# Moving a query projection, a key cast and a mix between the first attention and the first masked pass

## The chip, the cores and the metric

One core of a Trainium2 chip runs the whole kernel. The metric is the device time in microseconds (us); the figure before is the median of three runs. TensorE is called PE (PEld for its weight loads), VectorE DVE, ScalarE ACT, GpSimd POOL, SyncE SP.

## The reference, cut to what matters

A decoder of two layers: each step adds its result to `x` and normalises the rows.

```python
x = _layernorm(x + _L0_attn_ref(x, ...))            # "first attention"
x = _layernorm(x + _L0_xattn_ref(x, ctx_1024, ctx_1024, mask, key_padding, Wq, Wk, Wv, Wo))
x = ...                                              # FFN, causal attention, cross attention, MoE

# _L0_attn_ref: every row attends over its own 16 heads
scores = einsum('bshd,bsgd->bshg', q, k) / 4
context = einsum('bshg,bsgd->bshd', softmax(scores), v)
# _L0_xattn_ref, 16 heads of 16
qh = apply_rope(heads(q @ Wq.T), sin, cos); kh = apply_rope(heads(k @ Wk.T), sin, cos)
scores = qh kh / 4 + attn_mask; scores = where(key_padding, -1e9, scores)
```

There are two batches of 512 rows of `x` and 1024 rows of context, 256 wide. The second step is computed batch by batch: the "first pass" is its attention for batch 0.

## The kernel before

**Tiles of the first attention.** The 1024 rows are 8 tiles of 128 (NT = 8; i counts them; tiles 0 to 3 are batch 0). For each tile DVE multiplies queries and keys (line 251, 4096 wide), sums (1524), subtracts the maximum (1529), ACT exponentiates (1184), DVE multiplies by the values (259), PE sums that over the heads (`mix_sum`). One tile later DVE divides the sum (`normed_mix`, 1516), PE turns it (`mixed_turned`, 637), ACT copies it (`turned_att`), PE projects it (`mixed_projected`), and DVE adds it to X and takes the row moments (`residual`, 1484 to 1490). After four tiles `ln_step` writes the variances (1503), POOL takes the power (`rstd_half`, 1945), DVE normalises the rows (`ln_rows`, 1496).

**Work beside it.** The context's keys are projected in column blocks (`context_k`), four of batch 0 in the loop, four of batch 1 behind it; values in `context_v`. A key block goes ACT copy, swap of neighbouring rows by DMA, rotation on POOL (1934 to 1940), then a split of each fp32 number into three bf16 parts: ACT copies the first (`k0_part0`), POOL subtracts (1922), ACT copies the second (`k0_part1`), POOL subtracts (1928), SP stores the parts (`store_k0`). The queries of batch 0 are two blocks (`q0_projected`): ACT copies out (`q0_in`, 1177), SP swaps (481, 482), POOL multiplies by the sine (1972), DVE rotates (`q0_rope`, 1547 and 1549) and splits (`part_rest` 1554, `part2` 1559) with ACT in between (`part0`, `part1`).

**Mask.** The mask is loaded by SP (426) into memory that the value copies free. Four tiles of it are made: 0 and 1 on POOL (341, 343, 344), 2 and 3 on DVE (343, 344).

**Order.** Every engine runs its instructions in the order in which they are written, and semaphores join them. After the loop PE does `mix_sum(7)`, `mixed_turned(7)`, `mixed_projected(7)`, `context_k(4)` to `(7)`, the turning of the normed tiles 4 to 7 (747), `q0_projected(2)` and `(3)`, and then the first pass's scores. The scores also need the stored parts, loaded back by SP (`first_heads`, 403).

Of the kernel before, what the change touches and what calls it, by code (L numbers as in the profile page):

```python
# [22 lines left out]
NT = T // P  # L23
# [8 lines left out]
QT = S // P  # L32
# [19 lines left out]
def build(nc, t, out):  # L52
    ctx = ExitStack()
    with ctx:
# [84 lines left out]
        padv = [R1[:, 7168:8192], wq0[:].rearrange("p c s n -> p (c s n)")]  # L139
# [34 lines left out]
        def sg(name):  # L174
            if name not in S_:
                S_[name] = sem(name)
            return S_[name]
# [46 lines left out]
        def of_norm(eng, name, k, v):  # L224

            if v > 0:
                eng.wait_ge(sg(name), NT * k + v)
# [196 lines left out]
        def _(sp):  # L424
# [61 lines left out]
            def store_k0(n):  # L486
                m, c = n % KC, n // KC
                sp.wait_ge(sg("part_last"), n + 1)
                store(kpart(n), part_stored[n % 2], k0_parts, PART_K, m, c)

            for n in range(3):
                swap(n + 1, "k0", raw_k[(n + 1) % 2], "k0_swapped")
                store_k0(n)
            for n in range(2):
                swap(n, "q0", raw_q[n], f"q0_swapped{n}")
            sp.wait_ge(sg("k0_roped"), 4)
            sp.wait_ge(sg("v0_copied"), NC)
            load(maskraw, t["attn_mask"].rearrange("(t p) n -> p t n", p=P), "masks")
            store_k0(3)
            for n in range(2):  # L500
                sp.wait_ge(sg("part_last"), 4 + n + 1)
                store(qpart(n, 4), batch_stored[0], q0_parts, PART_Q, n, 0)
# [81 lines left out]
        def _(pe):  # L584
# [13 lines left out]
            def qkv(i):  # L598
                wait(pe, sg("qkv_copied"), i)
                if i == 1:  # L600
                    pe.wait_ge(loaded["stage_b"], 64)
                for n in range(2):
                    o = ps[n][:, 0:384]
                    for c in range(KC):
                        mm(o, xT[:, c, i * P:i * P + P], wqkv0[:, c, n * 384:n * 384 + 384], c == 0, False)
                    b = slice(n * 384, n * 384 + 384)
                    if i == 0:

                        m = mm(o, ones[0:1, :], first_bias[:, b], False, True)
                    else:  # L610
                        m = mm(o, ones_rows, bias_rows[:, b], False, True)
                m.then_inc(sg("qkv_ready"), 1)
# [74 lines left out]
            def q0_projected(n):  # L687
                m_, c_ = n % KC, n // KC
                wait(pe, sg("q0_copied"), n - 1)
                for c in range(KC):  # L690
                    m = mm(ps[2 + n % 2][:], wq0[:, c, 0, m_ * P:m_ * P + P], xT[:, c, c_ * 512:c_ * 512 + 512],
                           c == 0, c == KC - 1)
                m.then_inc(sg("q0_ready"), 1)

            qkv(0)
            for i in range(NT):
                if i == 1:
                    pe.wait_ge(loaded["misc"], 48)
                if i >= 1:
                    mix_sum(i - 1)  # L700
                if i + 1 < NT:
                    qkv(i + 1)
                if i >= 1:
                    mixed_turned(i - 1)
                if i % 2 == 0:
                    context_k(i // 2)
                if i >= 1:
                    mixed_projected(i - 1)
                if i == 6:
                    pe.wait_ge(sg("k0_copied"), 3)  # L710
                    first_rows_turned()
                if i == 7:
                    pe.wait_ge(loaded["qk0"], 32)
                    pe.wait_ge(sg("k0_copied"), 4)
                    of_norm(pe, "xT_copied", 0, QT)
                    q0_projected(0)
                    q0_projected(1)
                context_v(i)
            mix_sum(NT - 1)
            mixed_turned(NT - 1)  # L720
# [389 lines left out]
        def _(act):  # L1110
            ca = [0]
            link = chain(act, ch_s, ca)
# [20 lines left out]
            def k0_part1(n):  # L1133
                act.wait_ge(sg("part_rest"), n + 1)
                copy(kpart(n)[:, 1, :], work[1]).then_inc(sg("part_second"), 1)
# [43 lines left out]

            qkv_in(0)  # L1180
            for i in range(NT):
                act.wait_ge(sg("score_sub"), i + 1)
                wait(act, sg("prod2_ready"), i)
                act.activation(esc, ssc, ACT.Exp, scale=0.25).then_inc(sg("score_exp"), 1)  # L1184
                if i >= 2 and i % 2 == 0:
                    k0_part1(i // 2 - 1)
                if i + 1 < NT:
                    qkv_in(i + 1)
                if i >= 1:
                    turned_att(act, copy, i - 1, "0")  # L1190

                n = i // 2
                if i % 2 == 0:
                    act.wait_ge(sg("k0_ready"), n + 1)
                    wait(act, sg("k0_roped"), n - 1)
                    copy(raw_k[n % 2][0], ps[2 + n % 2][:]).then_inc(sg("k0_copied"), 1)
                if i == 6:
                    first_xT_out()
                if i == 7:
                    q0_in(0)  # L1200
                    q0_in(1)
                for s in range(2):
                    tile = 2 * i + s
                    act.wait_ge(sg("v0_ready"), tile + 1)
                    copy(v0[:, tile, :], ps[4 + s][:, 0:D]).then_inc(sg("v0_copied"), 1)
                if i % 2:
                    k0_part0(n)
            k0_part1(3)
            for n in range(2):
                act.wait_ge(sg("q0_roped"), n + 1)  # L1210
                part0(n, 4)
# [244 lines left out]
        def _(dve):  # L1456
# [56 lines left out]
            def normed_mix(i):  # L1513
                dve.wait_ge(sg("mix_sum"), i + 1)
                a = att[:, i, :].rearrange("p (h d) -> p h d", h=H)
                link(TT(a, ps[6][:, 256:512].rearrange("p (h d) -> p h d", h=H), col(mden[i % 2], HD), ALU.mult))
                dve.nop().then_inc(sg("mixed"), 1)
# [33 lines left out]
            def part_rest(n, base):  # L1551

                dve.wait_ge(sg("part_first"), base + n + 1)
                TT(work[2 + n % 2], chunk_in(n, base), qpart(n, base)[:, 0, :], ALU.subtract).then_inc(sg("part_rest"), 1)  # L1554

            def part2(n, base):

                dve.wait_ge(sg("part_second"), base + n + 1)
                TT(qpart(n, base)[:, 2, :], work[2 + n % 2], qpart(n, base)[:, 1, :], ALU.subtract).then_inc(sg("part_last"), 1)  # L1559
# [2 lines left out]
            part_rest(0, 4)  # L1562
            q0_rope(1)
            part2(0, 4)
            part_rest(1, 4)
            part2(1, 4)
            normed_mix(NT - 1)
            dve.wait_ge(sg("padv"), 1)
            mask_tile(dve, link, 0, 2)
            residual(NT - 1, 0, ps[6][:, 0:D], sg("y0"), NT, "0")  # L1570
            ln_step(0, NT - 1)
            mask_tile(dve, link, 0, 3)
            dve.nop().then_inc(sg("mask"), 1)

# [333 lines left out]
        def _(pool):  # L1908
# [63 lines left out]
                TT(raw_q[n][1], raw_q[n][1], cs[:, 1, 0:512], ALU.mult).then_inc(sg("q0_sined"), 1)  # L1972
            pool.wait_ge(sg("prod2_ready"), NT)
            mask_tile(pool, link, 0, 0)
            mask_tile(pool, link, 0, 1)
            pool.nop().then_inc(sg("mask"), 1)
            rstd_half(0, 1)

            def late_rope(n):

# [207 lines left out]
```

## Time and profile before

| | |
|---|---|
| median of 3 runs | 872.09 us (871.25 to 872.1) |
| the profiled execution | 871.78 us |
| its span in the trace | 869.7 us |
| PE busy | 768.0 us (88%) |
| DVE busy | 681.7 us (78%) |
| ACT busy | 473.4 us (54%) |
| POOL busy | 260.3 us (30%) |

The span is what the trace covers; the execution's own time has 2.1 us more around it. Busy shares are averages over stages with different limits, and the change lies in one short stage, between about 138 and 195 us from the span's start. There the waits in order of time count.

### The profile page before, as it was taken

Reading aid. Unit: us, or ns where it says so; the run is one execution under the profiler, and the core shown is the slowest. Engines: PE = TensorE matmul, PEld = TensorE weight load, DVE = VectorE, ACT = ScalarE, POOL = GpSimd, SP = SyncE. Lnnn points to the kernel's source line nnn. Section 1 sums busy time; section 2 is a strip of 40 time slices with the busy share of each in tenths; the row PEclk is TensorE's granted clock in tenths of the full one; section 3 lists DMA queues with packets and bytes.
Section 4 is the critical chain, followed back from the end, with each engine's and each line's share of the span. In section 5 each row is a group of like instructions: output and inputs, shape, how many; then the busy total and the mean of one; then the engine's idle time right before and its main releaser. Section 6 shows DMA issues by size and latency. Waiting matters only on the chain.

```text
span 869.7 us, 14164 instructions
## 1 busy us (share of the span) xinstructions
PE 768.0 (88%) x4576; PEld 514.2 (59%) x4576; DVE 681.7 (78%) x1336; ACT 473.4 (54%) x836; POOL 260.3 (30%) x242
## 2 busy tenths in 40 slices
PE   5978876678999999899999799999799899899985
PEld 3656655435555556555555545677467677567874
DVE  5999999569898989999986746975599998634566
ACT  1111112228787888787886439561589888322222
POOL 0534606443364580004400064621000100000045
PEclk7999999879999999999999999999999999999998
DMA  7310101531222225001110410031652122000340
GB/s 256 129 48 1 48 1 48 193 124 46 72 83 94 76 64 163 28 32 36 39 29 2 145 49 0 1 96 51 208 174 65 57 62 71 1 1 1 97 129 31
DMA packets 50397, 62.05 MB, mean 71 GB/s; under 512 B 4886, under 2 KB 42186, under 8 KB 50088
## 3 DMA queue, kind: packets, MB, share of 16 engines
q1 hardware_dynamic: 49288, 60.04, 21.1%
q0 software_dynamic: 768, 1.34, 0.4%
q8 instruction: 28, 0.46, 0.2%
q14 instruction: 25, 0.20, 0.1%
q10 hardware_dynamic: 288, 0.00, 0.0%
HBM read 39.05 MB, written 19.95 MB: 68 GB/s over the span
## 4 chain that ended last, share of the span: by engine, by line
PE 65%; DVE 21%; ACT 7%; issue 5%; POOL 2%; DMA 1%; POOLq 0%; ACTq 0%; DVEq 0%
PE psum L586 42%; PE psum L802 17%; DVE R L251 4%; DVE R L1524 4%; DVE R L259 4%; PE psum L829 3%; ACT R L1115 3%; ACT R L1232 2%; PE psum L1022 1%; ACT xT_s L1115 1%; DVE R L1559 1%; DVE stats L1489 1%; POOL slot_in L2110 1%; DVE work L1554 1%; PE psum L747 1%
## 5 line engine op out<-in xcount | busy, mean ns | idle before, releaser
L1232 ACT ACTIVATE R<-R,negm 128x1024 f32<-128x1024 f32 (+4 forms) x256 | 211.9, 852 | 25.8 <-DVE negm L1596 12.5
L802 PE MATMUL psum<-ident_s,R 128*128 128x128 f32 x1344 | 192.0, 275 | 22.7 <-ACT R L1115 13.7
L1115 ACT ACTIVATE R<-psum 128x512 f32<-128x512 f32 (+3 forms) x281 | 144.2, 518 | 101.4 <-PE psum L586 53.5
L802 PEld LDWEIGHTS psum<-ident_s,R 128*128 128x128 f32 x1344 | 153.6, 141 | 70.8 <-ACT R L1232 33.4
L1609 DVE COPY R<-psum 128x512 f32<-128x512 f32 (+1 forms) x192 | 122.7, 639 | 3.4 <-PE psum L802 3.2
L586 PE MATMUL psum<-qks 96*128 96x512 bf16 (+3 forms) x384 | 115.2, 356 | 1.6 <-DVE negm L1599 0.9
L2042 POOL COPY vst<-R 128x128 f32<-128x128 f32 (+2 forms) x64 | 18.3, 288 | 288.0 <-PE psum L586 223.2
L1599 DVE CUSTOM_DVE_ANT_0 R<-psum,R 128x1024 f32<-128x1024 f32 x64 | 77.9, 1220 | 20.3 <-issue 11.7
L586 PE MATMUL psum<-R,vst 128*32 128x512 f32 (+3 forms) x896 | 92.0, 496 | 0.0
L586 PEld LDWEIGHTS psum<-qks 96*128 96x128 bf16 x384 | 32.4, 98 | 57.2 <-DVE negm L1599 51.7
L586 PE MATMUL psum<-R,ident_s 128*128 128x256 f32 x256 | 58.7, 389 | 8.2 <-DVEq L1485 8.0
L1596 DVE CUSTOM_DVE_ANT_0 R<-psum,causal_s 128x128 f32<-128x128 f32 (+3 forms) x128 | 59.4, 484 | 7.9 <-issue 6.8
L586 PEld LDWEIGHTS psum<-R,ident_s 128*128 128x128 f32 x256 | 49.4, 195 | 17.2 <-DVE R L259 9.9
L1945 POOL TENSOR_TENSOR rstd<-small 128x4 f32<-128x4 f32 x12 | 16.4, 1370 | 137.1 <-DVE small L1503 137.1
L1115 ACT ACTIVATE work<-psum 128x512 f32<-128x512 f32 x64 | 37.8, 591 | 31.8 <-PE psum L586 31.8
L1184 ACT ACTIVATE R<-R 128x256 f32<-128x256 f32 x8 | 3.3, 416 | 93.9 <-DVE R L1529 93.9
L1599 DVE CUSTOM_DVE_ANT_0 R<-psum,cs 128x1024 f32<-128x1024 f32 x32 | 39.0, 1218 | 6.0 <-issue 5.9
L1599 DVE CUSTOM_DVE_ANT_0 R<-psum,xT_s 128x1024 f32<-128x1024 f32 x32 | 39.2, 1224 | 5.8 <-issue 3.6
L586 PE MATMUL psum<-wqkv,xT_s 128*128 128x384 f32 (+1 forms) x96 | 34.0, 486 | 10.5 <-DMA R<-bias_split 9.1
L251 DVE TENSOR_TENSOR R<-R 128x4096 f32<-128x4096 f32 x8 | 39.1, 4883 | 5.0 <-ACT R L1115 4.8
L829 PE MATMUL psum<-ident_s,work 128*128 128x128 f32 x256 | 40.1, 279 | 0.1
L1682 DVE TENSOR_REDUCE small<-R 128x1 f32<-128x1024 f32 x24 | 29.3, 1220 | 12.4 <-ACT R L1115 11.8
(288 smaller groups left out, 1306.0 us busy)
## 6 DMA issues: line engine op xcount, KB each, us to landing
qks<-q_parts SPq DMA_DIRECT2D x64, 96.0 KB
qks<-k_parts SPq DMA_DIRECT2D x32, 192.0 KB
R<-in_W SPq DMA_DIRECT2D x2, 2048.0 KB, 8.2
qks<-k_parts SPq DMA_DIRECT2D x32, 96.0 KB
q_parts<-R SPq DMA_DIRECT2D x7, 384.0 KB, 3.1
R<-in_ctxT SPq DMA_DIRECT2D x1, 2048.0 KB, 9.4
R<-in_attn_mask SPq DMA_DIRECT2D x1, 2048.0 KB, 8.6
q_parts<-R SPq DMA_DIRECT2D x7, 256.0 KB, 3.4
```

The source lines that it names most:

```text
L251: return eng.tensor_tensor(prodA.rearrange("p (h g d) -> p h g d", h=H, g=H)[:, h0:h1], q[:, h0:h1].unsqueeze(2).broadcast_to([P, n, H, HD ...
L259: return eng.tensor_tensor(prodB.rearrange("p (g h d) -> p g h d", g=H, h=H)[:, :, h0:h1], esc.rearrange("p (h g) -> p g h", h=H)[:, :, h0 ...
L586: return pe.matmul(o, l, r, start=a, stop=z, skip_group_check=True)
L802: m = pe.transpose(ps[bank][:, k * P:k * P + P], prob_of(p, j)[:, (k0 + k) * P:(k0 + k) * P + P], ident[:])
L829: m = pe.transpose(ps[7][:, q * P:q * P + P], otT[:, q * P:q * P + P], ident[:])
L1115: return act.activation(o, i, ACT.Copy)
L1232: act.activation(prob_of(p, j)[:, 0:w], tneg[j % 4][:, 0:w], ACT.Exp, bias=negm[:, j % 4:j % 4 + 1], scale=-1.0).then_inc(sg("exped"), 1)
L1524: link(dve.tensor_reduce(ssc, prodA.rearrange("p (n d) -> p n d", d=HD), AX, ALU.add))
L1596: m = dve.tensor_tensor_reduce(tneg[j % 4][:, 0:w], ps[b0][:, 0:w], mk, 1.0, HUGE, ALU.add, ALU.min, negm[:, j % 4:j % 4 + 1])
L1599: m = dve.tensor_tensor_reduce(tneg[j % 4], score_pair[j % 2], mk, 1.0, HUGE, ALU.add, ALU.min, negm[:, j % 4:j % 4 + 1])
L1609: dve.tensor_copy(pT[j // 4][:, k0:k0 + nk, (j % 4) * P:(j % 4) * P + P], ps[bank][:, 0:nk * P].rearrange("p (k q) -> p k q", k=nk))\
L1682: return dve.tensor_reduce(scl(c), src, AX, ALU.max, apply_absolute_value=True)
```

## The change

Five moves; no operation is added or taken away.

- PE: for i = 7, `q0_projected(0)` and `(1)` stand behind `mix_sum(6)` and ahead of `mixed_turned(6)`, in the place where the other turns of the loop project the next tile. They stood ahead of `context_v(7)`.
- ACT: both copies of the key block 3 stand ahead of tile 7's exponential. They stood behind the query and value copies. SP stores this block ahead of the query swaps and the mask load, no longer behind them.
- DVE: `normed_mix(7)` stands between the second parts of the two query blocks, no longer behind both.
- DVE: mask tile 2 stands behind tile 7's variances, no longer ahead of tile 7's residual.
- POOL: the second `rstd_half` stands between mask tiles 0 and 1, no longer behind both.

```diff
             for n in range(3):
                 swap(n + 1, "k0", raw_k[(n + 1) % 2], "k0_swapped")
                 store_k0(n)
+            store_k0(3)
             for n in range(2):
                 swap(n, "q0", raw_q[n], f"q0_swapped{n}")
...
             load(maskraw, t["attn_mask"].rearrange("(t p) n -> p t n", p=P), "masks")
-            store_k0(3)
...
                 if i + 1 < NT:
                     qkv(i + 1)
+                else:
+                    pe.wait_ge(loaded["qk0"], 32)
+                    pe.wait_ge(sg("k0_copied"), 4)
+                    of_norm(pe, "xT_copied", 0, QT)
+                    q0_projected(0)
+                    q0_projected(1)
                 if i >= 1:
                     mixed_turned(i - 1)
...
-                if i == 7:
-                    pe.wait_ge(loaded["qk0"], 32)
-                    pe.wait_ge(sg("k0_copied"), 4)
-                    of_norm(pe, "xT_copied", 0, QT)
-                    q0_projected(0)
-                    q0_projected(1)
                 context_v(i)
...
             for i in range(NT):
+                if i == NT - 1:
+                    k0_part0(3)
+                    k0_part1(3)
                 act.wait_ge(sg("score_sub"), i + 1)
...
-                if i % 2:
+                if i % 2 and i < NT - 1:
                     k0_part0(n)
-            k0_part1(3)
...
             part2(0, 4)
+            normed_mix(NT - 1)
             part_rest(1, 4)
             part2(1, 4)
-            normed_mix(NT - 1)
-            dve.wait_ge(sg("padv"), 1)
-            mask_tile(dve, link, 0, 2)
             residual(NT - 1, 0, ps[6][:, 0:D], sg("y0"), NT, "0")
-            ln_step(0, NT - 1)
+
+            def masked_between():
+                dve.wait_ge(sg("padv"), 1)
+                mask_tile(dve, link, 0, 2)
+
+            ln_step(0, NT - 1, masked_between)
...
             mask_tile(pool, link, 0, 0)
+            rstd_half(0, 1)
             mask_tile(pool, link, 0, 1)
             pool.nop().then_inc(sg("mask"), 1)
-            rstd_half(0, 1)
```

ACT in the last turn of the loop, before (`work0` and `work1` are the rotated key block and its rest, R4 the query copies, R1 the query parts):

```order
L1115 ACTIVATE R2<-psum 128x256 [waits v0_ready] x2
L1184 ACTIVATE R2<-R2 128x256 [waits prod2_ready,score_sub]
L1115 ACTIVATE attT<-psum 128x256 [waits y0,aT_ready]
L1177 ACTIVATE R4<-psum 128x512 [waits q0_ready] x2
L1115 ACTIVATE R2<-psum 128x256 [waits v0_ready] x2
L1115 ACTIVATE qks<-work0 128x512 [waits k0_roped,part_stored1]
L1115 ACTIVATE qks<-work1 128x512 [waits part_rest]
L1115 ACTIVATE R1<-upT 128x512 [waits q0_roped]
```

and in the changed kernel:

```order
L1115 ACTIVATE R2<-psum 128x256 [waits v0_ready] x2
L1115 ACTIVATE qks<-work0 128x512 [waits k0_roped,part_stored1]
L1115 ACTIVATE qks<-work1 128x512 [waits part_rest]
L1187 ACTIVATE R2<-R2 128x256 [waits prod2_ready,score_sub]
L1115 ACTIVATE attT<-psum 128x256 [waits y0,aT_ready]
L1177 ACTIVATE R4<-psum 128x512 [waits q0_ready] x2
L1115 ACTIVATE R2<-psum 128x256 [waits v0_ready] x2
L1115 ACTIVATE R1<-upT 128x512 [waits q0_roped]
```

The two key copies went from behind the value copies to ahead of the exponential.

DVE behind the loop, before (`work2` and `work3` are the rests of the two query blocks):

```order
L1559 TENSOR_TENSOR R1<-work2,R1 128x512 [waits part_second]
L1554 TENSOR_TENSOR work3<-upT,R1 128x512 [waits part_first]
L1559 TENSOR_TENSOR R1<-work3,R1 128x512 [waits part_second]
L1516 TENSOR_TENSOR att<-psum,small 128x256 [waits mix_sum]
L343 TENSOR_TENSOR R2<-R4,keyok 128x1024 [waits ch_v,ld_masks,padv]
L344 TENSOR_TENSOR R2<-R1,R2 128x1024 [waits ch_v]
L1484 TENSOR_TENSOR X<-X,psum 128x256 [waits y0,ch_v]
L1489 BN_STATS stats<-X 128x6 [waits ch_v]
L1490 BN_AGGR mv<-stats 128x2 [waits ch_v]
L1503 TENSOR_SCALAR small<-mv 128x4 [waits ch_v]
L1496 TENSOR_SCALAR X<-X,mv,rstd 128x256 [waits rstd_ready]
```

and in the changed kernel (its lines are numbered two higher):

```order
L1561 TENSOR_TENSOR R1<-work2,R1 128x512 [waits part_second]
L1518 TENSOR_TENSOR att<-psum,small 128x256 [waits mix_sum]
L1556 TENSOR_TENSOR work3<-upT,R1 128x512 [waits ch_v,part_first]
L1561 TENSOR_TENSOR R1<-work3,R1 128x512 [waits part_second]
L1486 TENSOR_TENSOR X<-X,psum 128x256 [waits y0]
L1491 BN_STATS stats<-X 128x6 [waits ch_v]
L1492 BN_AGGR mv<-stats 128x2 [waits ch_v]
L1505 TENSOR_SCALAR small<-mv 128x4 [waits ch_v]
L343 TENSOR_TENSOR R2<-R4,keyok 128x1024 [waits ld_masks,padv]
L344 TENSOR_TENSOR R2<-R1,R2 128x1024 [waits ch_v]
L1498 TENSOR_SCALAR X<-X,mv,rstd 128x256 [waits rstd_ready,ch_v]
```

The mix went two instructions up, and the mask's two went from ahead of the residual to between the variances and the rows.

POOL behind its key blocks, before:

```order
L1972 TENSOR_TENSOR R4<-R4,cs 128x512 [waits q0_swapped1]
L341 TENSOR_SCALAR R1<-keyok 128x1024 [waits ld_masks,prod2_ready]
L343 TENSOR_TENSOR R2<-R4,keyok 128x1024 [waits ch_p]
L344 TENSOR_TENSOR R2<-R1,R2 128x1024 [waits ch_p]
L343 TENSOR_TENSOR R2<-R4,keyok 128x1024 [waits ch_p]
L344 TENSOR_TENSOR R2<-R1,R2 128x1024 [waits ch_p]
L1945 TENSOR_TENSOR rstd<-small 128x4 [waits ch_p,var_ready]
```

and in the changed kernel:

```order
L1977 TENSOR_TENSOR R4<-R4,cs 128x512 [waits q0_swapped1]
L341 TENSOR_SCALAR R1<-keyok 128x1024 [waits ld_masks,prod2_ready]
L343 TENSOR_TENSOR R2<-R4,keyok 128x1024 [waits ch_p]
L344 TENSOR_TENSOR R2<-R1,R2 128x1024 [waits ch_p]
L1950 TENSOR_TENSOR rstd<-small 128x4 [waits var_ready,ch_p]
L343 TENSOR_TENSOR R2<-R4,keyok 128x1024
L344 TENSOR_TENSOR R2<-R1,R2 128x1024 [waits ch_p]
```

The power now waits for the variances between the two mask tiles.

## Rows read from the trace of the kernel before

**Rows 1.** The chain that ended last, 145 to 195: start, length, engine, what.

```profile
150.67 8.86 PE psum L586 x21
...
164.90 1.68 DVE upT L1549
...
177.17 0.39 ACT attT L1115
...
177.61 10.75 PE psum L586 x21
...
190.56 3.71 PE psum L586 x8
...
194.95 0.62 PE psum L586 x2
```

**Rows 2.** Stages: length; busy PE, PEld, DVE, ACT, POOL; clock granted; DMA share, GB/s.

```profile
166.40:176.40 10.00, 0.02 (x1) 0.00 (x0) 8.51 (x8) 2.52 (x4) 7.16 (x4) 0.64 0.59 197
176.40:183.00 6.60, 6.08 (x11) 3.18 (x12) 6.24 (x4) 0.38 (x1) 4.79 (x2) 0.50 0.43 141
...
195.00:320.00 125.00, 116.79 (x852) 71.83 (x853) 111.54 (x239) 103.02 (x131) 64.34 (x65) 1.00 0.23 75
```

**Rows 3.** Timeline, PE: start, length, line, operation, tiles, count, [idle before <-releaser].

```profile
137.86 7.14 PE L586 MATMUL psum<-R,ident_s 128*128 128x256 f32 x32 [0.21 <-DVEq L1485]
148.98 0.69 PE L637 MATMUL psum<-ident_s,att 128*128 128x128 f32 x2 [3.98 <-DVEq L1517]
152.75 5.04 PE L586 MATMUL psum<-xT_s,wq 128*128 128x512 f32 x8
```

**Rows 4.** Timeline: key block 3 on POOL, tile 7's subtraction and product on DVE.

```profile
145.16 1.16 POOL L1940 TENSOR_TENSOR work<-work,keyok 128x512 f32<-128x512 f32 x1
...
149.47 0.43 DVE L1529 TENSOR_TENSOR R<-R,small 128x256 f32<-128x256 f32 x1
...
151.12 4.42 DVE L259 TENSOR_TENSOR R<-R 128x4096 f32<-128x4096 f32 x1
...
160.53 1.15 POOL L1922 TENSOR_TENSOR work<-work,qks 128x512 f32<-128x512 f32 x1 [14.21 <-ACT qks L1115]
```

**Rows 5.** Timeline: operations of POOL and DVE that overlap.

```profile
131.77 1.15 POOL L1928 TENSOR_TENSOR qks<-work,qks 128x512 bf16<-128x512 f32 x1 [12.95 <-ACT qks L1115]
131.94 5.25 DVE L259 TENSOR_TENSOR R<-R 128x4096 f32<-128x4096 f32 x1
...
175.53 2.45 POOL L343 TENSOR_TENSOR R<-R,keyok 128x1024 f32<-128x1024 f32 x1
175.92 0.41 DVE L1516 TENSOR_TENSOR att<-psum,small 128x256 f32<-128x256 f32 x1
```

**Rows 6.** SP's DMAs, 133 to 162: KB, us to landing; the mask's issue and first use.

```profile
k_parts<-qks SPq DMA_DIRECT2D x1, 384.0 KB, 2.8
...
R<-R SPq DMA_DIRECT2D x4, 128.0 KB, 2.5
...
160.18 0.52 SPq L426 DMA_DIRECT2D R<-in_attn_mask  x1
...
168.90 1.29 POOL L341 TENSOR_SCALAR R<-keyok 128x1024 f32<-128x1024 bf16 x1 [2.88 <-DMA R<-in_attn_mask]
```

**Rows 7.** Timeline: an ACT copy and a DVE step of the query split.

```profile
166.60 0.63 ACT L1115 ACTIVATE R<-upT 128x512 bf16<-128x512 f32 x1 [4.26 <-DVE upT L1549]
...
168.59 0.69 DVE L1549 TENSOR_TENSOR upT<-upT,R 128x512 f32<-128x512 f32 x1
```

**Rows 8.** Timeline: tile 7's residual, the power, the normed rows, a mask step on DVE.

```profile
182.38 0.42 DVE L1484 TENSOR_TENSOR X<-X,psum 128x256 f32<-128x256 f32 x1
...
183.88 1.03 POOL L1945 TENSOR_TENSOR rstd<-small 128x4 f32<-128x4 f32 x1 [2.61 <-DVE small L1503]
...
184.94 1.39 DVE L1496 TENSOR_SCALAR X<-X,mv,rstd 128x256 f32<-128x256 f32 x4 [1.14 <-POOL rstd L1945]
...
187.62 1.22 DVE L344 TENSOR_TENSOR R<-R 128x1024 f32<-128x1024 f32 x1
```

## The prediction

> **What bounds the kernel now.** I read the stages first: in all of them but one stretch PE is nearly full (116.8 of 125 us in the first pass, [rows 2]). The exception is the joint between the first attention and the first pass: from 166.4 to 176.4 PE does nothing, and the clock granted to it falls to the lower level (0.50, 1.2 GHz, still so from 176.4 to 183.0) [rows 2]. Then I read the chain of waits through that joint [rows 1]. It goes over one PE piece from 150.67 (projection of tile 6, query blocks 0 and 1, values), POOL's tail of key block 3, the query split (first released step: 164.90 to 166.58), the last mix, ACT's copy of it (177.17 to 177.55), a second PE piece (177.61, 10.75 us), the second pair of query blocks (190.56, 3.71 us), and ends in the first scores at 194.95. So whatever lets the copy of the mix end earlier moves the whole first pass, unless another input of that pass is later.
>
> Two covers are empty: PE is idle from 145.00 (137.86 + 7.14) to 148.98 [rows 3], and POOL stands 14.21 us from the rotated key block (145.16 + 1.16 = 146.32) to its next operation, waiting for an ACT copy that the program puts late [rows 4].
>
> **Key block 3.** From 146.32 in the new order: ACT copy 0.63 [rows 7], POOL 1.15 [rows 4], ACT 0.63, POOL 1.15 [rows 5], with a tenth of a microsecond at each handover: the second POOL operation lies at about 149.0 to 150.1. ACT's next work, the exponential, comes only when the subtraction of 149.47 is done, so nothing on ACT is delayed. But that POOL operation overlaps the subtraction. When POOL and DVE both read SBUF at 131.77, DVE's product took 5.25 instead of 4.42 us [rows 4, 5]: it stood until POOL was done at 132.92. An operation that reads PSUM was not held (0.41 us beside a POOL operation at 175.92) [rows 5]. The subtraction has never stood beside POOL, so its bounds are 0 and 150.1 - 149.47 = 0.65; I take 0.65, since it has two SBUF operands as the product of 131.94 has; with 0 the forecast would be 0.65 lower. Tile 7's product then ends at 155.54 (151.12 + 4.42, [rows 4]) + 0.65 = 156.2. The Trainium skill ("SBUF — State Buffer", section "SBUF: two separate sides") says that a DVE operation with two SBUF inputs and a GpSimd operation that reads SBUF exclude each other for the whole instruction; by it the subtraction waits and the sum has the 0.65. The product in [rows 5] agrees with the page; no row shows the subtraction itself.
>
> **Query blocks 0 and 1.** What they wait for on PE (key copy 3, transposed rows) is there before 137.86. Their eight products take 3.71 at the upper level (the same products for the other blocks, [rows 1]), so 145.0 to 148.7, just ahead of the turn at 148.98; at the lower level it was 5.04 [rows 3], which would push that turn by 1.0 us, and this turn is not on the way to 156.2. ACT copies them behind the exponential (150.6) and the copy of tile 6, by about 152.5. SP now has three key stores ahead of the swaps, issued from 150.1 in some 1.8 us; they land 2.8 us after issue, a swap 2.5 [rows 6]. The second swap, issued by 154.2, lands between 156.7 and, if it queues behind the stores' packets, 157.5; the first about a microsecond sooner. DVE's product of tile 7 holds POOL's sine off until 156.2 anyway. Two sine products of some 1.15 each (the same shape, [rows 4]) and DVE's rotations of 0.69 [rows 7] then take turns: the second step of block 0 ends near 160.1, against 166.58 now [rows 1], so 6.5 us earlier. Bounds: 5.5 if the swaps land a microsecond later, 8.2 if nothing collides.
>
> **The mask's load** is issued once the values are copied. Without the query products ahead of them they end near 155 on ACT, so the issue moves from 160.18 to about 155. It took 8.7 us to POOL's first use, with the three key stores inside its time [rows 6]; now those are ahead of it. It lands between 162 and 164; I take 162.5.
>
> **The split.** From 160.1: ACT copy (to 160.8), DVE rest (161.5), rotation of block 1 (162.9), during which the mask lands. POOL's three operations on mask tile 0 (1.29 [rows 6], then 2.45 each [rows 5]) now interleave. The third part of block 0 stands behind the first of them and ends at 164.8. Then DVE comes to the moved mix. That adds a wait: block 1's last two steps, ACT's copies and SP's store are queued behind it. The sum over heads starts when tile 6's residual is added (156.8) and takes 7.1 [rows 3], so it ends at 163.9, before DVE is there; if it took 8.8 at the lower level, the mix would end at 165.9, while block 1's rest has to stand behind POOL's second operation until 167.05 in any case. So the wait costs nothing. The rest ends at 167.7, ACT's second copy at 168.4, and ACT's copy of the mix, still behind it in program order, at 168.75, against 177.55 now: 8.8 us earlier. Of that, 6.5 is the earlier start and 2.3 that the mix no longer follows the last step and that fewer mask operations stand in the split's way.
>
> **From the copy of the mix to the scores** it was 194.95 - 177.55 = 17.4 [rows 1], with PE at the lower level until 183.0 [rows 2]. In the new kernel PE has half a microsecond of turning between 163.9 and 168.8, so I assume the same fall and the same 17.4: scores at 186.15. If the clock stays up, the second PE piece (21 matmuls, 10.75) is about 2.4 us shorter.
>
> **The rows.** What was hidden is now late next. The residual follows the projection (about 171.2), variances 1.5 later (182.38 to 183.88, [rows 8]) at 172.7. Then DVE's mask step (1.22), POOL's power (1.03), DVE's second mask step (1.22), POOL's first step on tile 1 (2.25 without a wait) and the rows (1.39) [rows 5, 8] exclude each other in turn: rows normed from 178.4 to 179.8. PE's piece ends 168.75 + 10.8 = 179.6. The two arrive together, and I add nothing.
>
> **The stores.** The last query part is done near 170.5, was done at 176.0; the loads of the first heads move with it by some 5 us and did not release the scores before, which came from ACT's copy of the queries. They stay about as far ahead of the scores, less 3 us.
>
> **The sum** against the profiled execution: 871.78 - 8.8 = 862.98 (the 0.65 is already in 156.2), since the chain of waits goes through the first scores and on without a break. The profiled execution lies 0.31 under the median of 872.09, so against the median it is 863.3.
>
> **Rivals.** (a) The rows become the bound. POOL wins the exclusion once or twice more: both steps of its tile 1 go ahead of the rows (+2.3), or the split meets one operation more (+2.3), or the mask lands at 164. For it: three of the split's steps stood behind the mask's operations before, and the rows now lie between two. The scores come 2.5 to 5 later: gain 4 to 6.3, time 866 to 868. (b) PE stays at the upper level through the joint, since its work is less interrupted: the gap from 145 to 149 is filled, and what is left behind 163.9 is about 5 us with one turn in it. The PE piece is 2.4 shorter, and if the rows come early too (DVE's two mask steps ahead of POOL), the gain is 11 to 12.5: 859.5 to 861. (c) Slower: the clock. New holes lie in front of the projection (165.3 to 168.8) and, by (a), in front of the turned rows. If PE enters the first pass at the lower level, the pass, in which it is busy 116.8 of 125 us [rows 2], loses up to a microsecond in each. The 8.8 are gone when it stays low for about 9 us of the pass, and beyond that the kernel is slower: at 15 us it is 878. Against it: after the last hole the level was back within the 6.6 us that [rows 2] show, under steady work. The Trainium skill ("TensorE: Matmul & The Clock Gate", section "HAM oscillation — how this bites in real kernels") says that a PE which waits between short pieces of work falls back to half rate again and again; [rows 2] show one such fall here, no run yet a repeated one. (d) No change: the scores then wait for something that did not move, such as the loads of the first heads or the mask for DVE, 8.8 us behind where I put it. The trace names none such, and all of those move with the change. That the change doesn't do what it says would need the query products to wait at 145.0; their inputs are there.
>
> **How the numbers follow.** The forecast has 0.52: a gain of 7.3 to 10.3, 861.8 to 864.8. (a) 0.18, (b) 0.16, (c) 0.08, (d) 0.06. The range reaches over the forecast, most of (a) and nearly all of (b): 859.8 to 867.5. Faster by over 0.2% (1.7 us; about what a measurement of this kernel can tell from no change) is the forecast, (a) and (b): 0.86; within it (d): 0.06; slower (c): 0.08. The predicted time is the likeliest case's, 863.3.
>
> **What would show it.** Right: PE's query products between 145 and 149; POOL's last key step at about 150; the first sine product near 156.2; the copy of the mix near 168.8; scores near 186. The exponential of tile 7 shifted by 0.65 shows the exclusion, and one at its old time that the subtraction isn't held. The rows starting after PE has finished its second piece show (a); a clock of 1.00 from 164 to 180 shows (b); one of 0.50 behind the first scores shows (c); scores that wait for a DMA show (d). What would make it wrong: swaps that land far behind the stores ahead of them, or a mask that lands inside the split's first half.

## The result

The changed kernel took 863.13 us (median of 4 runs, 861.54 to 863.78) against 872.10 before (4 runs): ratio 0.9886, 95% interval 0.9865 to 0.9908. It was forecast at 863.3. The profiled execution took 863.78 us with a span of 862.0.

The chain of waits of the changed kernel through the joint (start, length, engine, what); its line numbers are mostly two higher on DVE and five higher on POOL. It answers to [rows 1]:

```profile
151.19 1.00 DVE R L1531
...
153.40 4.43 DVE R L259
...
158.48 8.85 PE psum L586 x32
...
167.35 0.43 DVE att L1518
...
169.48 2.06 DVE R L1561
...
175.29 4.53 DVE X L1498 x2
...
179.87 0.45 PE psum L747 x2
...
181.76 3.71 PE psum L586 x8
...
186.15 0.62 PE psum L586 x2
```

Three things differ from before. POOL's key tail and PE's products of query blocks 0 and 1 are gone from the chain (those at 181.76 are of blocks 2 and 3, as before). The subtraction of tile 7 (1531) takes 1.00 us, it took 0.43 [rows 4]. And the chain leaves PE's second piece for the normed rows (1498).

In this execution the whole first attention came 1.72 us later (subtraction at 151.19, was 149.47): 0.90 of it from the first loads on (tile 0's product starts at 12.64, was 11.74), the rest ahead of tile 6's product (122.09, was 120.36), before anything that was moved. So I compare lengths. From tile 7's subtraction to the first scores, called the **joint** from here on, it was 45.48 us (149.47 to 194.95) and is 34.96 (151.19 to 186.15): 10.52 shorter. Behind the first scores it was 674.75 and is 675.85: 1.10 longer. With the 1.72 ahead that makes the 7.7 us between the spans (869.7 and 862.0). A second execution of the same kernel has a joint of 35.75 and 675.71 behind it.

The timeline in the changed kernel (answers to [rows 3 to 5] and [rows 8]):

```profile
146.64 3.60 PE L586 MATMUL psum<-xT_s,wq 128*128 128x512 f32 x8
...
150.74 1.16 POOL L1933 TENSOR_TENSOR qks<-work,qks 128x512 bf16<-128x512 f32 x1 [0.74 <-ACT qks L1115]
151.19 0.99 DVE L1531 TENSOR_TENSOR R<-R,small 128x256 f32<-128x256 f32 x1
...
156.81 3.36 POOL L1977 TENSOR_TENSOR R<-R,cs 128x512 f32<-128x512 f32 x2 [4.92 <-DMA R<-R]
...
158.48 8.83 PE L586 MATMUL psum<-R,ident_s 128*128 128x256 f32 x32 [2.56 <-DVEq L1487]
...
164.88 1.04 POOL L341 TENSOR_SCALAR R<-keyok 128x1024 f32<-128x1024 bf16 x1 [4.71 <-DMA R<-in_attn_mask]
...
167.35 0.42 DVE L1518 TENSOR_TENSOR att<-psum,small 128x256 f32<-128x256 f32 x1 [2.59 <-PE psum L586]
...
169.35 0.36 ACT L1115 ACTIVATE attT<-psum 128x256 f32<-128x256 f32 x1
...
169.77 1.13 PE L586 MATMUL psum<-wout,attT 128*128 128x256 f32 x4 [1.44 <-ACT attT L1115]
...
170.85 7.03 PE L586 MATMUL psum<-R,upT 128*128 128x512 f32 x16
...
174.85 2.39 POOL L343 TENSOR_TENSOR R<-R,keyok 128x1024 f32<-128x1024 f32 x1
175.29 5.17 DVE L1498 TENSOR_SCALAR X<-X,mv,rstd 128x256 f32<-128x256 f32 x4
...
177.32 2.35 POOL L344 TENSOR_TENSOR R<-R 128x1024 f32<-128x1024 f32 x1
```

The reader should see here: the query products fill PE's hole; POOL's key tail is done at 151.90; the mix (1518) stood 2.59 us, because the sum over heads took 8.83 us; PE's second piece took 1.13 and 7.03 us; the four rows took 5.17 us instead of 1.39 [rows 8], with POOL's two steps of mask tile 1 in their way. Row by row:

```profile
175.29 2.10 DVE L1498 TENSOR_SCALAR X<-X,mv,rstd 128x256 f32<-128x256 f32 x1
...
177.31 2.50 DVE L1498 TENSOR_SCALAR X<-X,mv,rstd 128x256 f32<-128x256 f32 x1
...
179.74 0.72 DVE L1498 TENSOR_SCALAR X<-X,mv,rstd 128x256 f32<-128x256 f32 x2
```

The first stood until POOL's first step was done (174.85 + 2.39), the second until the second was (177.32 + 2.35); the last two took 0.72 together.

And the clock, as in [rows 2]. The third number from the right is the granted clock; first of the kernel before, then of the changed one:

```profile
149.00:156.00 7.00, 6.00 (x12) 3.26 (x13) 6.36 (x6) 0.69 (x2) 0.00 (x0) 0.53 0.00 0
```

```profile
156.00:164.00 8.00, 5.52 (x18) 4.60 (x19) 6.99 (x9) 1.60 (x3) 3.36 (x2) 0.79 0.82 307
...
169.00:176.00 7.00, 6.23 (x17) 3.17 (x18) 6.24 (x8) 1.91 (x4) 4.99 (x3) 1.00 0.33 112
...
190.00:191.00 1.00, 1.00 (x7) 0.93 (x6) 0.31 (x2) 0.88 (x2) 1.00 (x1) 0.50 0.00 0
```

Taken microsecond by microsecond, the granted clock was below 1.00 twice in this stretch before, from 148 to 156 and from 169 to 183. In the changed kernel it was so twice again, but for a shorter time: from 158 to 163, inside the sum over heads, and from 189 to 193, at the opening of the first pass, behind the scores.

### The profile page after: what moved, and what is told of

Read it like the earlier page. It is cut to its first block, busy times and chain, and to the rows that moved or that the text cites. A ratio compares the mean times of both kernels' runs of the same rounds, so it can differ in the third digit from the quotient of the medians.

```text
span 862.0 us, 14165 instructions
## 1 busy us (share of the span) xinstructions
PE 769.3 (89%) x4576; PEld 516.1 (60%) x4576; DVE 680.9 (79%) x1336; ACT 473.9 (55%) x836; POOL 263.2 (31%) x242
## 4 chain that ended last, share of the span: by engine, by line
PE 64%; DVE 22%; ACT 6%; issue 5%; POOL 1%; DMA 1%; POOLq 0%; SPq 0%; ACTq 0%; DVEq 0%
PE psum L586 40%; PE psum L802 18%; DVE R L251 5%; DVE R L259 4%; DVE R L1526 4%; PE psum L829 3%; ACT R L1115 3%; ACT R L1234 2%; DVE X L1498 1%; PE psum L1022 1%; DVE stats L1491 1%; ACT xT_s L1115 1%; POOL slot_in L2115 1%; PE psum L747 1%; DVE X L1486 1%
## 5 line engine op out<-in xcount | busy, mean ns | idle before, releaser
L1950 POOL TENSOR_TENSOR rstd<-small 128x4 f32<-128x4 f32 x12 | 17.3, 1440 | 136.3 <-DVE small L1505 136.3
L1687 DVE TENSOR_REDUCE small<-R 128x1 f32<-128x1024 f32 x24 | 29.3, 1220 | 12.4 <-ACT R L1115 11.8
```

Source lines behind the costliest of these rows:

```text
L1687: return dve.tensor_reduce(scl(c), src, AX, ALU.max, apply_absolute_value=True)
```

## The experiments

All are measured as a ratio to the kernel before, run beside them, and by the joint in their trace. The table is worked out from those traces: subtraction start, first scores, their difference.

| kernel | median us | ratio (95%) | joint us |
|---|---|---|---|
| before | 872.1 | 1 | 149.47 to 194.95: 45.48 |
| changed | 863.13 | 0.9886 (0.9865 to 0.9908) | 151.19 to 186.15: 34.96 |
| changed again | 863.22 | 0.9885 (0.9864 to 0.9905) | 149.94 to 185.69: 35.75 |
| key block undone | 866.43 | 0.9930 (0.9906 to 0.9954) | 149.83 to 189.61: 39.78 |
| query products undone | 868.41 | 0.9945 (0.9926 to 0.9964) | 149.47 to 189.47: 40.00 |
| mix undone | 863.58 | 0.9904 (0.9878 to 0.9931) | 149.43 to 184.72: 35.29 |
| mask and power undone | 865.92 | 0.9926 (0.9903 to 0.9950) | 150.08 to 188.81: 38.73 |
| key block alone | 869.31 | 0.9944 (0.9922 to 0.9966) | 150.66 to 191.97: 41.31 |
| query products alone | 871.84 | 0.9965 (0.9944 to 0.9986) | 149.80 to 192.02: 42.22 |
| both alone | 863.49 | 0.9880 (0.9843 to 0.9918) | 149.72 to 186.29: 36.57 |
| POOL waits for the rows | 862.37 | 0.9876 (0.9857 to 0.9895) | 149.72 to 182.75: 33.03 |
| sum kept warm | 862.60 | 0.9883 (0.9863 to 0.9904) | 150.22 to 185.92: 35.70 |
| both of these | 862.06 | 0.9871 (0.9851 to 0.9892) | 149.44 to 181.77: 32.33 |

The kernel before had medians of 872.1 to 874.68 in the different sets, so the ratios are what to compare.

### Undoing one part of the change

Key block 3 back in its place (ACT and SP):

```diff
-            store_k0(3)
             for n in range(2):
                 swap(n, "q0", raw_q[n], f"q0_swapped{n}")
...
+            store_k0(3)
...
-                if i == NT - 1:
-                    k0_part0(3)
-                    k0_part1(3)
...
-                if i % 2 and i < NT - 1:
+                if i % 2:
                     k0_part0(n)
+            k0_part1(3)
```

> The changed kernel with one part undone: the copies of key block 3 on ACT are again behind the value copies, and its store on SP again behind the mask's load. Theory (the chain needs both parts, keys and queries): POOL's key tail stands behind DVE's product of tile 7 again, the two sine products start some 3 to 4 us later than the 5.6 us after the subtraction that the changed kernel has, and 2 to 3.5 us of its gain go: 865 to 867 us; from tile 7's subtraction to the first scores 37 to 38.5 us (changed kernel 35.0, before 45.5). Rival (the query projection is the whole gain, the key tail was hidden beside it): 863 us, 35 us.

The query products back ahead of `context_v(7)`:

```diff
-                else:
...
-                    q0_projected(0)
-                    q0_projected(1)
...
+                if i == 7:
...
+                    q0_projected(0)
+                    q0_projected(1)
                 context_v(i)
```

> The changed kernel with one part undone: the products of query blocks 0 and 1 again ahead of the values of tile 7. Theory: the swaps and the sine products come some 3 us later, and the sum over heads ends 1 to 2 us later, though at the upper clock level again; 2 to 4 us of the gain go: 865 to 867 us, 37 to 39 us from the subtraction to the first scores. Rival (the key tail was the whole gain): 863 us, 35 us.

The mix back behind both query blocks:

```diff
             part2(0, 4)
-            normed_mix(NT - 1)
             part_rest(1, 4)
             part2(1, 4)
+            normed_mix(NT - 1)
```

> The changed kernel with one part undone: the last mix again behind both query blocks. What the prediction says: the mix then follows block 1's last step, ACT's copy of it comes 2 to 3 us later, 864.5 to 866 us. Rival, from the trace of the changed kernel: DVE stood 2.59 us in front of the mix, because the sum over heads ran at the lower clock level and ended late; with the mix behind, block 1's last steps fill that wait, the mix starts at the same time, and the time is 862 to 863.3 us, the same or a little less.

Mask tile 2 and the power back:

```diff
+            dve.wait_ge(sg("padv"), 1)
+            mask_tile(dve, link, 0, 2)
             residual(NT - 1, 0, ps[6][:, 0:D], sg("y0"), NT, "0")
-            ln_step(0, NT - 1, masked_between)
+            ln_step(0, NT - 1)
...
-            rstd_half(0, 1)
             mask_tile(pool, link, 0, 1)
             pool.nop().then_inc(sg("mask"), 1)
+            rstd_half(0, 1)
```

> The changed kernel with two parts undone: DVE's mask tile 2 again ahead of the residual of tile 7, and POOL's power again behind its mask tile 1. Theory (the rows are late next and decide): residual and power now stand behind three or four mask steps that exclude each other, the rows end some 2 us later than in the changed kernel, 864.5 to 866 us, 36.5 to 38 us from the subtraction to the first scores. Rival (PE's second piece decides, the rows are hidden): 863 us, 35 us.

Key block and query products each cost something when undone: the joint grows by some 4 to 5 us, and the ratios show a loss too (for the key block the intervals just touch); both rivals fall. The size was set too low for the joint (39.78 and 40.00 where 37 to 39 were expected), and with the query products undone also for the time (868.41, 1.4 above its band). The sine products on POOL, key block undone and then query products undone:

```profile
158.60 1.16 POOL L1931 TENSOR_TENSOR qks<-work,qks 128x512 bf16<-128x512 f32 x1 [0.74 <-ACT qks L1115]
159.71 2.48 POOL L1975 TENSOR_TENSOR R<-R,cs 128x512 f32<-128x512 f32 x2
```

```profile
160.69 3.19 POOL L1977 TENSOR_TENSOR R<-R,cs 128x512 f32<-128x512 f32 x2 [10.53 <-DMA R<-R]
```

In the first they stand right behind POOL's own key tail, in the second POOL waits for the swaps: each strand is the other's next bound. In the first, tile 7's subtraction takes 0.42 us, in the second 0.97, with the key tail beside it.

The mix undone changes nothing that can be told from noise: 0.9904 against 0.9886, with intervals that overlap, and a joint of 35.29. The prediction's 2 to 3 us aren't there, and the rival comes nearer: the mix starts 16.25 us after the subtraction, 16.16 in the changed kernel, and 863.58 us lies 0.3 above the rival's band and 0.9 below the prediction's. But the sum over heads was at the upper level here (7.14 us, ready at 163.85), so the mix stood behind block 1's last step and not behind the sum. PE's second piece came at the lower clock level:

```profile
165.68 0.41 DVE L1518 TENSOR_TENSOR att<-psum,small 128x256 f32<-128x256 f32 x1
...
167.36 2.07 PE L586 MATMUL psum<-wout,attT 128*128 128x256 f32 x4 [0.47 <-ACT attT L1115]
...
169.44 8.67 PE L586 MATMUL psum<-R,upT 128*128 128x512 f32 x16
```

With mask and power undone the residual waits behind mask tile 2 and the power behind POOL's whole mask; rows at 178.79, and PE, idle from its second piece (done at 175.55) until then, does the next products in 6.29 us instead of 3.70:

```profile
175.38 0.42 DVE L1486 TENSOR_TENSOR X<-X,psum 128x256 f32<-128x256 f32 x1
177.72 1.03 POOL L1948 TENSOR_TENSOR rstd<-small 128x4 f32<-128x4 f32 x1 [0.18 <-DVE small L1505]
178.79 1.38 DVE L1498 TENSOR_SCALAR X<-X,mv,rstd 128x256 f32<-128x256 f32 x4 [1.22 <-POOL rstd L1948]
...
181.83 6.29 PE L586 MATMUL psum<-xT_s,wq 128*128 128x512 f32 x8 [0.47 <-ACT xT_s L1115]
```

The theory (rows decide) holds, at 865.92 us inside the stated band; the joint was a little above its own. Mask and power were not undone one by one.

### One part alone, and two

Each is the kernel before with only the parts of the change that are named. The key block alone:

```diff
+            store_k0(3)
...
-            store_k0(3)
...
+                if i == NT - 1:
+                    k0_part0(3)
+                    k0_part1(3)
                 act.wait_ge(sg("score_sub"), i + 1)
...
-                if i % 2:
+                if i % 2 and i < NT - 1:
                     k0_part0(n)
-            k0_part1(3)
```

> The kernel before with the key block alone moved: its two ACT copies ahead of tile 7's exponential and its store ahead of the query swaps. Theory (keys and queries are two strands that both must come before the split; with one alone the other is next): the sine products still wait for swaps of queries that are copied out at 156 to 158, the split starts 3 to 4 us earlier instead of 6.5; 867 to 870 us, 40 to 43 us from tile 7's subtraction to the first scores (before 45.5, changed 35.4). Rival (the key tail was the whole stall): 863 to 865 us.

The query products alone:

```diff
                 if i + 1 < NT:
                     qkv(i + 1)
+                else:
...
+                    q0_projected(0)
+                    q0_projected(1)
...
-                if i == 7:
...
-                    q0_projected(0)
-                    q0_projected(1)
                 context_v(i)
```

> The kernel before with the projection of query blocks 0 and 1 alone moved. Theory: the key tail (ACT, POOL, ACT, POOL behind the value copies) holds the sine products, which start some 3.5 us later than with both moved; 866 to 869 us, 40 to 42 us from the subtraction to the first scores, and the subtraction takes 0.43 us, since no POOL operation stands beside it. Rival (the projection is the whole gain): 863 to 865 us.

Both of these pieces together, and none of the other three moves:

> The changed kernel with the mix, mask tile 2 and the power in their old places: keys and queries alone are moved. Theory (these two give the split its early start; the other three moves only keep the rows from being late): what undoing mask and power cost alone, 2.8 us, and nothing for the mix: 865 to 866.5 us, 38 to 40 us to the first scores. Rival (the three need each other, and without them the start is given back at the rows): 868 us or more.

Alone, the key block gives 0.0056 of the time (4.9 us), the query products 0.0035 (3.0 us), and both rivals fall. The median of the query products alone, 871.84, lies above its band, and their joint of 42.22 just above its own; the ratio is the better number, since the kernel before was slower in that set as well. Both together, with the other three moves left out, give 0.9880 (0.9843 to 0.9918): no difference from the whole change that these intervals can tell, though they leave room for some 3 us either way, and the joint is 0.8 to 1.6 us longer than in the changed kernel. So these two moves give most of the gain at least; the other three by themselves were not run. In the trace the two alone shorten the joint by 4.17 and 3.26, together by 8.91; the intervals of the ratios don't settle whether the surplus is real. The band of 865 to 866.5 for both was missed by 1.5 us, and the joint's of 38 to 40 by 1.4: undoing mask and power costs 2.8 us by the medians when the mix stays early, and nothing to be seen in the time when the mix is late too. In this kernel block 1's last steps come ahead of the mix and clear of POOL's mask, and the residual is at 171.91, not at 175.38:

```profile
171.91 0.42 DVE L1486 TENSOR_TENSOR X<-X,psum 128x256 f32<-128x256 f32 x1
176.47 1.03 POOL L1948 TENSOR_TENSOR rstd<-small 128x4 f32<-128x4 f32 x1 [0.18 <-POOL R L344]
177.53 1.38 DVE L1498 TENSOR_SCALAR X<-X,mv,rstd 128x256 f32<-128x256 f32 x4 [3.64 <-POOL rstd L1948]
```

### The rows and the sum's clock

> The changed kernel once more, beside the three that follow: 862 to 864 us by every theory, 35 us from tile 7's subtraction to the first scores. It shows how much of what the first trace had is there every time: the sum over heads at the lower clock level (8.8 us), PE's second piece at the upper one (8.1 us, not 10.75), and rows that end behind that piece.

In this second execution the sum over heads took 7.16 us, at the upper level, and the mix started 14.47 after the subtraction instead of 16.16; PE's second piece was at the upper level as in the first; the rows again ended behind it. The level had fallen and come back earlier, under tile 6's projection and the values (from 151 to 156), and it fell again in the next query products (4.95 us instead of 3.70) and at the opening of the pass. So of the three things expected, the first is not there every time. The second execution's clock:

```profile
150.00:154.00 4.00, 2.31 (x6) 1.74 (x7) 3.45 (x4) 1.66 (x4) 0.64 (x1) 0.73 0.61 198
...
157.00:164.40 7.40, 7.14 (x32) 6.00 (x32) 5.54 (x9) 1.89 (x3) 1.92 (x2) 1.00 0.75 283
```

POOL starts mask tile 1 only when the rows are normed:

```diff
             rstd_half(0, 1)
+            of_norm(pool, "normed", 0, NT)
             mask_tile(pool, link, 0, 1)
```

> The changed kernel with one wait more: POOL starts its mask tile 1 only when DVE has normed the rows, so that nothing of POOL stands between power and rows. Theory (the rows, held by POOL's two mask steps, decide the first scores): rows done in 1.4 us and some 3.7 us sooner, PE turns them right behind its second piece, first scores 1.4 us earlier, 33.5 us from the subtraction, and PE's clock has less of a hole to fall in at the opening of the first pass (up to 1.2 us more): 860.5 to 862 us. Rival (the second piece decides): 863 us, 35 us. Second rival (POOL's late tile 1 holds up the first row maximum, which waits for the mask): 864 us or more, with DVE waiting for POOL at the first scores.

```profile
173.56 1.38 DVE L1498 TENSOR_SCALAR X<-X,mv,rstd 128x256 f32<-128x256 f32 x4
175.02 3.17 POOL L343 TENSOR_TENSOR R<-R,keyok 128x1024 f32<-128x1024 f32 x1 [1.87 <-DVE X L1498]
175.98 0.60 PE L747 MATMUL psum<-ident_s,X 128*128 128x128 f32 x4
```

The rows take 1.38 us again, PE turns them behind its second piece, and the joint is 33.03, 1.9 and 2.7 us less than in the changed kernel's two executions: the theory is right on the mechanism. The second rival is not seen: the first row maximum doesn't wait for POOL. In time it gave 0.9876 against 0.9885 beside it, with intervals that overlap, and 862.37 us lies just above its band. That execution took 677.85 us behind the scores, 2.1 more than the changed kernel beside it. The clock from 440 to 460 us behind the first scores, in this kernel and then in the changed one:

```profile
622.75:642.75 20.00, 19.35 (x162) 14.50 (x161) 16.74 (x61) 17.19 (x40) 1.19 (x5) 0.87 0.42 136
```

```profile
626.15:646.15 20.00, 18.95 (x182) 14.04 (x181) 18.05 (x68) 18.03 (x45) 1.23 (x6) 1.00 0.44 147
```

The kernel with both pieces alone has the same fall there and 677.91 us, without the added wait. So the fall needn't come from the edit, and whether the 2.7 us of the joint are there in the time is open.

All these kernels run the same instructions behind that stage, and yet the stretch behind the first scores has four lengths in their traces: 674.68 to 674.75 us (before, mix undone, mask and power undone, sum kept warm); 675.63 to 675.89 where the clock fell at the opening of the first pass (changed, changed again, key block undone, key block alone, both of these); 676.13 and 676.18 with the query products undone and alone; and the two with 677.85 and 677.91. A gain in the joint of less than some 3 us can be hidden by that.

9 products between the values of tile 7 and the sum (18 matmuls, 2.17 us in the trace):

```diff
                 context_v(i)
+            pe.wait_ge(sg("qkv_copied"), NT)
+            busy(9, 0)
             mix_sum(NT - 1)
```

> The changed kernel with 9 small products on PE between the values of tile 7 and the last sum over heads (some 2 us, into a bank that nobody reads), to fill the hole in front of that sum. Theory of the prediction (the mix's wait costs nothing, since POOL's mask step holds block 1's rest anyway): the sum takes 7.1 us, the mix starts some 1.7 us earlier, but the first scores come as before: 862.5 to 863.5 us. Rival (the lower clock level in the sum was worth its 1.7 us): 861 to 862 us.

```profile
164.69 0.42 DVE L1520 TENSOR_TENSOR att<-psum,small 128x256 f32<-128x256 f32 x1 [0.90 <-PE psum L586]
...
165.26 2.28 DVE L1558 TENSOR_TENSOR work<-upT,R 128x512 f32<-128x512 f32 x1
...
168.53 2.08 PE L586 MATMUL psum<-wout,attT 128*128 128x256 f32 x4 [2.87 <-ACT attT L1117]
...
170.61 8.71 PE L586 MATMUL psum<-R,upT 128*128 128x512 f32 x16
```

The sum is at the upper level (7.16 us in the chain) and the mix 1.7 us earlier than in the changed kernel's first trace. Of that, 0.3 us reach the end of ACT's copy (18.25 after the subtraction, 18.52 there), and nothing the scores: block 1's rest (1558) takes 2.28 us instead of 0.86, behind POOL's mask step, PE is idle for 2.87 us meanwhile, and it is now the second piece that runs at the lower level. The theory of the prediction fits, by joint (35.70) and time (862.6). The changed kernel's second execution says the same without the added products: sum at the upper level, joint 35.75.

> Both of the last two edits. Theory (the sum's clock and POOL's hold of the rows each cover the other): more than the sum of the two alone, 859.5 to 861 us, 32 to 33 us from the subtraction to the first scores. Rival (they don't meet): the same as the better of the two alone, 860.5 to 862 us.

The joint is 32.33, inside its band and 0.70 less than with the wait alone. ACT's copy of the mix ends 17.56 us after the subtraction, 18.27 there, and with the rows out of the way that difference reaches the scores, as the theory has it. But one trace of each doesn't show that the edits cover each other: the two executions of the changed kernel differ by 0.79. The median, 862.06, missed its band of 859.5 to 861 by a microsecond, and 0.9871 (0.9851 to 0.9892) can't be told from the changed kernel's 0.9885. The opening of the pass was at the lower level in that trace (675.63 us behind the scores, against 674.68 in the kernel with warm sum).

## Why the prediction was right, point by point

Times after tile 7's subtraction; forecast from 149.47, measured from 151.19 and, second execution, from 149.94.

| step | forecast | measured | second |
|---|---|---|---|
| subtraction, own length | 1.08 | 0.99 | 0.98 |
| mask's first use (POOL, 341) | 13.0 | 13.69 | 14.75 |
| last mix starts | 15.3 | 16.16 | 14.47 |
| ACT's copy of it ends | 19.3 | 18.5 | 17.3 |
| PE's second piece ends | 30.1 | 26.7 | 25.4 |
| rows normed | 28.9 to 30.3 | 29.3 | 28.7 |
| first scores | 36.7 | 35.0 | 35.75 |

- **Key tail and query products.** Right. Query products in 3.60 us, ended 0.95 us ahead of the subtraction; the first block's rotation done 10.25 after it (forecast 10.6). Undoing either costs, and both without the other moves give a gain that can't be told from the whole.
- **The exclusion.** Right: the subtraction takes 0.97 to 0.99 in every kernel with the key tail beside it, and 0.42 to 0.43 in the three without (key block undone, query products alone, before). The forecast of 0.65 was 0.56. What the Trainium skill says ("SBUF — State Buffer", section "SBUF: two separate sides") of a DVE operation with two SBUF inputs beside a GpSimd operation that reads SBUF holds for this instruction too.
- **The mix's place.** The step said that of the 8.8 us, 2.3 came from the mix no longer following the last step and from fewer mask operations in the way. As an effect of the move it failed: with the mix undone ACT's copy of the mix ends 17.9 after the subtraction (166.93 + 0.38 - 149.43), between the two executions of the changed kernel. With the mix early, the sum over heads was its later input (DVE stood 2.59 and 0.90 us in front of it), and ACT's copy of block 1's rest still came ahead of its own. The likelier branch, a sum that is done before DVE is there, did not come. The other did in the first execution, a sum at the lower level whose wait costs nothing since POOL's mask step holds block 1's rest; the kernel with the warm sum agrees with that.
- **From the copy to the scores, 17.4.** Two terms were mis-sized, against each other. PE's second piece was 8.1 us, not 10.75, since the clock didn't fall there; this is rival (b), and its sign, a clock of 1.00 from 164 to 180, is there. And the rows ended 2.6 to 3.3 us behind it, not with it, since POOL's second step of tile 1, too, went ahead of three of the four rows; this is rival (a). (No row shows the 2.25 that the forecast gave POOL's first step: it took 2.39 here, and 2.14 to 2.15 in the later mask tiles of before.) With the rows kept clear and the piece at the upper level the joint is 33.03; with the piece at the lower level and the rows out of the chain (mix undone) it is 35.29. Together the two moved the scores by 0.96 (16.44) in one execution and, with a later fall of the clock, by 1.1 the other way (18.49) in the next.
- **The clock before.** The prediction reads one fall of the clock in this stretch, from [rows 2], and knows of no repeated one. The trace of before has an earlier one, 0.53 from 149 to 156 (shown above): behind the hole from 145 to 149 tile 6's projection took 2.08 us and the query products 5.04. In the changed kernel they took 1.13 and 3.60.
- **What follows.** Rival (c) came in small: the clock fell at the opening of the first pass, and the stretch behind the first scores grew by 1.10 and 0.96 us. So 10.5 and 9.7 us of joint became 9 of time, near the 8.8 that was forecast from a joint alone. The number was right partly by luck, because these errors cancel.

## What to carry to other kernels

A stall at a joint with two strands that must meet is worth what the later strand leaves: move both, and measure each alone to know it. Where two engines keep each other out, as POOL's mask steps did with the rows, look at what the one has queued when the other is released: one wait that held POOL back shortened the joint by 1.9 to 2.7 us here, though the time doesn't show it. With nearly every edit, and between two executions of one kernel, the clock's fall came at another place; a gain that is read from one trace should be given some doubt, here 0.8 us for the joint and up to 3 us for what follows it.

## What the runs showed of the hardware that I had not expected

- The same program, twice: the sum over heads took 8.83 us, at the lower level, in one execution and 7.16, at the upper, in the next. PE had been idle for 2.56 us before the first of them. In the next it had already been at the lower level under the work ahead of the sum (tile 6's projection took 1.93 us, 1.13 in the first), and was back at the upper one when the sum began.
- Four row operations on DVE in direct succession are not one hold of SBUF: a queued POOL step came in between the first and the second, and they took 2.10, 2.50 and 0.72 us (the last two).
- The stretch behind the first scores differed by up to 3.2 us between kernels that run the same instructions there (674.68 to 677.91), with falls of the clock at different places.
- Swaps issued right behind three key stores landed 2.0 us after issue (median of four; 2.5 before, [rows 6]), where the prediction had allowed 0.8 us more. The DMAs of the changed kernel from 149 to 157:

```profile
R<-R SPq DMA_DIRECT2D x4, 128.0 KB, 2.0
k_parts<-qks SPq DMA_DIRECT2D x1, 384.0 KB, 3.1
```
